# Two product buffers of eleven fields with stores of 11, 11 and 10, four operand slots, and a first tile cut into 1, 2, 3, 4, 11, 11

## The chip, the cores and the metric

The kernel runs on one core of a Trainium2 chip. The metric is the device time of one execution in microseconds (us). Before the change it is 1271.4 us, the median of three runs (1271.17 to 1271.62). VectorE (DVE), GpSimd (POOL) and ScalarE (ACT) compute here; SyncE (SP) and ACT issue the transfers; TensorE is not used.

## What is computed

```python
r_inputs = normal(2048, 32, 64)                     # (samples, fields, embedding)
x   = inputs.reshape(-1, F, D)                      # F = 32, D = 64
xt  = transpose(x, (0, 2, 1))                       # (B, 64, 32)
had = einsum('bhd,bmd->bhmd', xt, xt)               # (B, 64, 64, 32)
had = had.reshape(B, F, D, D)                       # (B, 32, 64, 64)
iu, ju = triu_indices(D, k=1)                       # 2016 pairs, column over row
V   = had[:, :, iu, ju]
return V.reshape(B, -1)                             # (2048, 32 * 2016) float32
```

For each sample, 32 blocks ("fields" in the kernel) of 2016 products of two inputs are written: 64,512 numbers, 258,048 bytes a sample, 528.48 MB in all. The input is 16.78 MB. Nothing is summed; each output number is one multiplication.

## The kernel before

The batch of 2048 samples is cut into TILES = 16 tiles of P = 128 samples, one sample in each partition. A tile of input (even_odd, 8 KB in each partition) is loaded whole into one of SLOTS = 10 operand slots. Its output, 32 fields of 8064 bytes in each partition, is produced in units. A unit is a run of fields (8 in all tiles but the first; in the first 2, 6, 8, 8, 8): it is computed into one of BUFFERS = 2 product buffers and then stored by one transfer whose rows are the unit's fields of one sample, contiguous on both sides (8 x 8064 = 64,512 bytes in each partition). Units are numbered c = 0 to 64 through all tiles, and unit c uses buffer c % 2.

In each unit DVE computes the rows 0 to 31 of the triangle (the helper at L129, 1520 products in a field) and POOL the rows 32 to 62 (L154, 496 products in a field). Each does so with 17 instructions whose length grows with the number of fields in the unit; their number does not. DVE takes its first operand from even_twice, a copy in PSUM of the even rows of the tile, written twice side by side by ACT (L100, L101), two tiles deep.

Five programs run side by side, each in its written order, and are tied by semaphores:

- ACT issues the loads of the first SLOTS tiles (L94), runs one small copy that brings in its table (L107), and then for each tile t waits for its load and for DVE to be through with tile t - 2, makes the two copies, and issues the load of tile t - 2 + SLOTS once POOL is also through with tile t - 2.
- DVE waits at a tile's first unit for the copies, and at every unit from c = 2 on for the store of unit c - 2 to have landed, since the buffer is the same.
- POOL waits at a tile's first unit for the load, and at every unit for the same store.
- SP waits until DVE and then POOL are through with unit c and issues its store (L174). At the end it waits for all stores (L185).

So the order of the work around the change is set by the two product buffers: unit c is computed while unit c - 1 is being stored, and can't begin before unit c - 2 has landed.

Of the kernel before, what the change touches and what calls it, by code (L numbers as in the profile page):

```python
# [1 line left out]

# [4 lines left out]
MULT = mybir.AluOpType.mult  # L7

P = 128
SLOTS = 10  # L10
BUFFERS = 2
DOUBLED = 2
GROUP = 8
PAD = 8
DOUBLED_PAD = 32
FIRST_GROUPS = (2, 6, 8, 8, 8)


def interleaved(*runs):
# [19 lines left out]
def build(nc: bass.Bass, x_dram: bass.AP, out_dram: bass.AP):  # L39
    batch, F, two, D = x_dram.shape  # L40
# [7 lines left out]
    W = H - 1  # L48
    assert F == D and out_dram.shape[1] == F * PAIRS

    first_plan, f = [], 0
    for k in FIRST_GROUPS:
        first_plan.append((f, f + k))
        f += k
    plan = [(f, f + GROUP) for f in range(0, F, GROUP)]
    assert first_plan[-1][1] == F
    UNITS, FIRST_UNITS = len(plan), len(first_plan)

    upper = interleaved((0, D // 2 + 1), (D // 2 + 1, D))
# [8 lines left out]
    with ExitStack() as ctx:  # L68

        even_odd = ctx.enter_context(nc.sbuf_tensor("even_odd", [P, SLOTS, STRIDE], F32))  # L70

        even_twice = ctx.enter_context(nc.psum_tensor("even_twice", [P, DOUBLED, DOUBLED_STRIDE], F32))
        warm = ctx.enter_context(nc.sbuf_tensor("warm", [P, PAD], F32))
        products = [ctx.enter_context(nc.sbuf_tensor(f"products{b}", [P, GROUP * PAIRS], F32))
                    for b in range(BUFFERS)]

        sbuf_pads_set = ctx.enter_context(nc.semaphore("sbuf_pads_set"))
        psum_pads_set = ctx.enter_context(nc.semaphore("psum_pads_set"))
        x_loaded = [ctx.enter_context(nc.semaphore(f"x_loaded{s}")) for s in range(SLOTS)]
        act_warm = ctx.enter_context(nc.semaphore("act_warm"))  # L80
# [11 lines left out]
        def _(act):  # L92
            def load(t):
                act.dma_start(even_odd[:, t % SLOTS, 0:F * H], x_tiles[t]).then_inc(x_loaded[t % SLOTS], 16)  # L94

            def double(t):
                fields = even_odd[:, t % SLOTS, 0:F * H].rearrange("p (f two d) -> p f two d", two=2, d=D)
                even = fields[:, :, 0, :]
                twice = even_twice[:, t % DOUBLED, 0:F * W].rearrange("p (f w) -> p f w", w=W)
                nc.scalar.copy(twice[:, :, 0:D - 1], even[:, :, 1:D]).then_inc(even_doubled, 1)  # L100
                nc.scalar.copy(twice[:, :, D - 1:W], even).then_inc(even_doubled, 1)  # L101

            for t in range(SLOTS):
                load(t)
# [5 lines left out]
            for t in range(TILES):  # L110
                act.wait_ge(x_loaded[t % SLOTS], 16 * (t // SLOTS + 1))
                if t >= DOUBLED:
# [91 lines left out]
```

## Time and profile before

| | |
|---|---|
| median of three runs | 1271.4 us |
| the profiled execution | 1273.87 us |
| its span, first to last instruction | 1272.0 us |
| DVE busy | 895.8 us (70%), 1107 instructions |
| POOL busy | 730.9 us (57%), 1110 instructions |
| ACT busy | 32.2 us (3%), 34 instructions |
| transfers | 545.43 MB, mean 429 GB/s over the span |
| stores | 63 of 8064 KB, one of 6048 KB, one of 2016 KB |
| loads | 16 of 1024 KB |

The span is 1.9 us shorter than the time of the same execution, and 0.6 us longer than the median of the three runs. "DMA share" in the rows is the mean busy share of the 16 DMA engines; a packet is counted where it begins, so that over a stretch as short as a packet (some 2.4 us for a row of 64,512 bytes) it can stand well above or below 1.

### The profile page before, as it was taken

To read this page: it belongs to the slowest core of one execution; us is meant where nothing else is said; L and a number is where in the kernel's file an instruction comes from. 1 tells how busy PE (TensorE), PEld (TensorE's weight loads), DVE (VectorE), ACT (ScalarE), POOL (GpSimd) and SP (SyncE) were. 2 spreads that over 40 slices of the span, in tenths; PEclk is the share of its full clock that TensorE was granted. 3 is DMA by queue.
4 is the path that set the end of the run, shared out by engine and by line. 5 is a ranking of instruction groups with operands and counts; after the bars stand their busy time and mean duration, and the time that the engine had idled before them with its cause. 6 is when DMAs were issued, how large, how long until landed. Compare 5 with 4: busy or idle time off the path is not lost.

```text
span 1272.0 us, 2471 instructions
## 1 busy us (share of the span) xinstructions
DVE 895.8 (70%) x1107; ACT 32.2 (3%) x34; POOL 730.9 (57%) x1110
## 2 busy tenths in 40 slices
DVE  6766858768586675866866866866866866866862
ACT  1000000000000000000000000000000000000000
POOL 6564746647466473655655654655655654755651
DMA  9999999999999999999999999999999999999998
GB/s 381 448 425 437 432 441 424 438 433 428 419 430 430 439 422 423 428 424 446 428 424 444 430 424 422 448 428 422 449 426 424 448 426 425 448 424 426 449 422 365
DMA packets 11684, 545.43 MB, mean 429 GB/s; under 512 B 1296, under 2 KB 1296, under 8 KB 1296
## 3 DMA queue, kind: packets, MB, share of 16 engines
q1 hardware_dynamic: 9360, 528.49, 96.2%
q10 hardware_dynamic: 2304, 16.78, 3.2%
q14 instruction: 20, 0.16, 0.0%
HBM read 16.78 MB, written 528.48 MB: 429 GB/s over the span
## 4 chain that ended last, share of the span: by engine, by line
DMA 62%; DVE 36%; ACTq 0%; issue 0%; ACT 0%; DVEq 0%
DMA out_dram<-products 62%; DVE products L129 36%; ACTq L94 0%; ACT even_twice L101 0%; ACT even_twice L100 0%; DVEq L68 0%; ACT warm L107 0%; ACT L107 0%; DVEq L138 0%
## 5 line engine op out<-in xcount | busy, mean ns | idle before, releaser
L129 DVE TENSOR_TENSOR products<-even_twice,even_odd 128x976 f32<-128x976 f32 (+18 forms) x1105 | 895.7, 887 | 351.0 <-DMA out_dram<-products 342.5
L154 POOL TENSOR_TENSOR products<-even_odd 128x112 f32<-128x112 f32 (+17 forms) x1105 | 730.5, 707 | 513.7 <-DMA out_dram<-products 508.8
L100 ACT COPY even_twice<-even_odd 128x992 f32<-128x992 f32 x16 | 15.8, 988 | 1058.8 <-DVE products L129 1058.8
L101 ACT COPY even_twice<-even_odd 128x1024 f32<-128x1024 f32 x16 | 16.1, 1009 | 0.0
L107 ACT ACT_TABLE_LOAD x1 | 1.3, 1283 | 6.0 <-issue 6.0
L132 DVE MEMSET even_twice<- 128x32 f32 x2 | 0.1, 85 | 0.8 <-PEq L197 0.8
L156 POOL MEMSET even_odd<- 128x80 f32 x1 | 0.2, 165 | 0.3 <-POOLq L197 0.3
L197 POOL MEMSET const-float32-0.0<- 128x1 f32 x1 | 0.1, 98 | 0.2 <-issue 0.2
L107 ACT COPY warm<-even_odd 128x8 f32<-128x8 f32 x1 | 0.2, 197 | 0.0
L197 POOL MEMSET const-uint8-127<- 128x1 uint8 x1 | 0.1, 102 | 0.0
L197 POOL MEMSET const-bfloat16-1.0<- 128x1 bf16 x1 | 0.1, 101 | 0.0
L197 POOL MEMSET const-float32-1.0<- 128x1 f32 x1 | 0.1, 98 | 0.0
## 6 DMA issues: line engine op xcount, KB each, us to landing
out_dram<-products SPq DMA_DIRECT2D x63, 8064.0 KB, 24.0
even_odd<-x_dram ACTq DMA_DIRECT2D x16, 1024.0 KB, 25.4
out_dram<-products SPq DMA_DIRECT2D x1, 6048.0 KB, 21.3
out_dram<-products SPq DMA_DIRECT2D x1, 2016.0 KB, 12.7
```

The costliest lines, as they stand in the source:

```text
L100: nc.scalar.copy(twice[:, :, 0:D - 1], even[:, :, 1:D]).then_inc(even_doubled, 1)
L101: nc.scalar.copy(twice[:, :, D - 1:W], even).then_inc(even_doubled, 1)
L107: nc.scalar.copy(warm[:, :], even_odd[:, 0, F * H:F * H + PAD]).then_inc(act_warm, 1)
L129: return nc.vector.tensor_tensor(place(buffer, k, i, m), first, second, MULT)
L132: nc.vector.memset(even_twice[:, s, F * W:F * W + DOUBLED_PAD], 0.0).then_inc(psum_pads_set, 1)
L154: return nc.gpsimd.tensor_tensor(place(buffer, k, i, m), first, second, MULT)
L156: nc.gpsimd.memset(even_odd[:, :, F * H:STRIDE], 0.0).then_inc(sbuf_pads_set, 1)
L197: nc = bacc.Bacc("TRN2", target_bir_lowering=False, num_devices=1)
```

## The change

The product buffers hold eleven fields in place of eight (88,704 bytes in each partition). A tile is stored in units of 11, 11 and 10 fields in place of four units of 8. The first tile is cut into 1, 2, 3, 4, 11 and 11 fields in place of 2, 6, 8, 8, 8. There are four operand slots in place of ten, so four loads are issued ahead and twelve in the course of the run, in place of ten and six. The number of units falls from 65 to 6 + 15 x 3 = 51.

```diff
-SLOTS = 10
+SLOTS = 4
 BUFFERS = 2
 DOUBLED = 2
-GROUP = 8
+GROUP = 11
 PAD = 8
 DOUBLED_PAD = 32
-FIRST_GROUPS = (2, 6, 8, 8, 8)
+FIRST_GROUPS = (1, 2, 3, 4, 11, 11)
+GROUPS = (11, 11, 10)
...
-    first_plan, f = [], 0
-    for k in FIRST_GROUPS:
-        first_plan.append((f, f + k))
-        f += k
-    plan = [(f, f + GROUP) for f in range(0, F, GROUP)]
-    assert first_plan[-1][1] == F
+    def groups(sizes):
+        ends = list(accumulate(sizes))
+        assert ends[-1] == F and max(sizes) <= GROUP
+        return [(end - k, end) for end, k in zip(ends, sizes)]
+
+    first_plan, plan = groups(FIRST_GROUPS), groups(GROUPS)
     UNITS, FIRST_UNITS = len(plan), len(first_plan)
```

## Rows read from the trace of the kernel before

**Rows 1.** The page, DMA busy share in tenths over 40 slices of the span.
```profile
DMA  9999999999999999999999999999999999999998
```
**Rows 2.** The waits: who waited for whom, us in total, times, longest.
```profile
DVE products L129 <- DMA out_dram<-products: 342.5, 63, 8.2
```
**Rows 3.** Windows: stretch, length, busy of each engine, clock, DMA share, GB/s.
```profile
27.00:68.00 41.00, 27.80 (x35) 0.00 (x0) 22.58 (x35) 1.00 1.02 438
584.00:660.00 76.00, 55.84 (x68) 1.93 (x2) 45.47 (x68) 1.00 1.00 433
```
**Rows 4.** Timeline near 620 us: start, us, engine, line, instructions [idle before].
```profile
621.92 13.98 DVE L129 TENSOR_TENSOR products<-even_twice,even_odd 128x1008 f32<-128x1008 f32 x17 [5.03 <-DMA out_dram<-products]
621.97 11.41 POOL L154 TENSOR_TENSOR products<-even_odd 128x496 f32<-128x496 f32 x17 [7.62 <-DMA out_dram<-products]
```
**Rows 5.** Chain that ended last, in order: start, us, what.
```profile
9.42 4.40 DVE products L129 x17
...
81.76 27.02 DMA out_dram<-products
...
320.03 28.24 DMA out_dram<-products
...
479.81 28.12 DMA out_dram<-products
...
597.93 23.96 DMA out_dram<-products
...
635.93 24.56 DMA out_dram<-products
...
1171.02 24.64 DMA out_dram<-products
```
**Rows 6.** Windows of the last microseconds.
```profile
1266.00:1268.00 2.00, 0.00 (x0) 0.00 (x0) 0.00 (x0) 1.00 0.23 97
1268.00:1270.00 2.00, 0.00 (x0) 0.00 (x0) 0.00 (x0) 1.00 0.07 32
```
**Rows 7.** Timeline of the start.
```profile
0.73 5.22 ACTq L94 DMA_DIRECT2D even_odd<-x_dram  x10
5.78 13.69 POOL L154 TENSOR_TENSOR products<-even_odd 128x124 f32<-128x124 f32 x34 [4.88 <-DMA even_odd<-x_dram]
5.99 1.28 ACT L107 ACT_TABLE_LOAD   x1 [5.99 <-issue]
7.38 0.98 ACT L100 COPY even_twice<-even_odd 128x992 f32<-128x992 f32 x1
9.42 15.08 DVE L129 TENSOR_TENSOR products<-even_twice,even_odd 128x252 f32<-128x252 f32 x34 [8.47 <-ACT even_twice L101]
```
**Rows 8.** Windows of the start.
```profile
0.00:27.00 27.00, 15.61 (x37) 5.18 (x6) 14.42 (x40) 1.00 0.92 372
1.20:1.70 0.50, 0.00 (x0) 0.00 (x0) 0.00 (x0) 1.00 0.00 0
1.70:2.20 0.50, 0.00 (x0) 0.00 (x0) 0.00 (x0) 1.00 0.76 164
3.00:12.00 9.00, 2.58 (x10) 5.18 (x6) 6.22 (x20) 1.00 1.00 419
16.00:18.50 2.50, 2.50 (x5) 0.00 (x0) 2.50 (x7) 1.00 0.87 265
```
**Rows 9.** Windows around the store issued at 362.30 us.
```profile
362.30:363.05 0.75, 0.00 (x0) 0.00 (x0) 0.00 (x0) 1.00 0.20 86
363.05:363.40 0.35, 0.00 (x0) 0.00 (x0) 0.00 (x0) 1.00 5.20 2212
```
**Rows 10.** DMA queues from 28 to 550 us: packets, MB, share of 16 engines.
```profile
q1 hardware_dynamic: 3805, 216.57, 96.2%
q10 hardware_dynamic: 1162, 8.41, 3.8%
q14 instruction: 8, 0.07, 0.0%
```
**Rows 11.** DMA queues from 550 to 1240 us.
```profile
q14 instruction: 12, 0.10, 0.0%
```

More of the change, by code:

```diff
@@ L1 @@
 from contextlib import ExitStack
+from itertools import accumulate
 import concourse.bass as bass
```

## The prediction, made before the changed kernel was timed

> **What bounds the kernel now.** I read the DMA line of the page first. It is at nine tenths or more in 39 of 40 slices [rows 1]. The compute engines have room: DVE sat idle 342.5 us in 63 waits, all for stores to land [rows 2]. The windows say how full the wire is: from 584 to 660 us, one tile without a load, the DMA share is 1.00 and the rate 433 GB/s [rows 3]. The timeline gives the slack: DVE computes a unit in 13.98 us and then waits 5.03 us [rows 4], so a store is issued 5 us before the one ahead of it has landed. The chain alternates DVE work of 14.0 us and a store of 23.96 us [rows 5]: 38.0 us for two units of eight fields, 2.374 us a field. That looks like a chain bound by latency, but the 24 us hold 5 us of queueing behind the store ahead; the wire sets 38.0. The last windows show a tail: from 1266 us the share is 0.23, then 0.07, which is one engine of sixteen [rows 6]. That last engine sets every landing, and so the chain.
>
> So the time is the bytes at the steady rate plus the time in which the wire is idle. Larger units change no bytes. What counts is idle wire in the ramp, what the moved loads cost where they now stand, and what longer rows cost.
>
> **Steady state, edit by edit.** DVE: 17 instructions take 4.40 us for two fields [rows 5] and 13.98 us for eight [rows 4], so a unit of k fields takes 1.2 + 1.6k us (the first two units, 2 and 6 fields, took 15.08 us together [rows 7]; this gives 15.2). Eleven fields: 18.8 us; ten: 17.2. POOL: 13.69 us for units of 2 and 6, 11.41 for 8 [rows 4, 7], so 2.3 + 1.14k: 14.8 us for eleven. The wire needs 11 x 2.374 = 26.1 us and 23.7. The tightest place is eleven fields computed behind a store of ten: 23.7 - 18.8 = 4.9 us of slack, the 5.0 of now; elsewhere 7.3 and 8.9. The wire stays full, so units of 11, 11, 10 gain nothing there and lose nothing. Cost 0, hidden by the store in flight; without that cover it would be at once what exceeds it.
>
> Rows of stores grow from 64,512 to 88,704 bytes. The loads' packets show what small packets cost: q10 moved 8.41 MB in 3.8% of 16 x 522 us, 317 us, or 0.309 us for 8192 bytes; q1 216.57 MB in 96.2%, or 0.304 us for as much [rows 10]. So a packet costs about 5 ns beyond its bytes (1 to 9 with the rounding). No row shows a packet longer than 64,512 bytes. If none can be, each row falls into two: 8 more packets on each engine in each of 47 large units, 376 in all. At 5 to 9 ns that is 2 to 3 us; I take 3. Bounds: 0 (a row stays one packet, or the fewer stores give it back) and 7 (twice the dearest packet). The bytes and their order on each engine are unchanged, which excludes a large gain.
>
> The Trainium skill (DMA: Bandwidth & Descriptors, How a descriptor splits into AXI transactions) has a rule against this change: a descriptor that does not start on a 256-byte boundary pays beats that it does not use. 64,512 is 252 x 256, so every large store now starts aligned; 88,704 is 346.5 x 256, and of the six half rows of a tile four would start off it. By the rule that is about 16 beats of some 8,060, or 0.2% of 1,192 us: 2.4 us more. No row here shows it, as all packets now are aligned; with it the time would be 1294.
>
> **Fewer instructions.** 51 units in place of 65 issue 22% fewer. The chain's plain store takes 23.96 us, but five in the second half take 24.56 to 24.94 [rows 5], 3.9 us more in sum, in a stretch with 12 packets of the instruction queue [rows 11]: 0.32 us each. With 20 in the run (8 and 12 [rows 10, 11]) at 22% fewer: -1.3 us (0 if that isn't the cause).
>
> **Six loads moved.** Each slot is refilled when tile t - 2 is through and needed two tiles later, 150 us; so nobody waits for a load. But they leave the start and run beside stores. Six stores in the first half of the chain, those beside a load, took 27.02 to 28.24 us (first 81.76, last 479.81) in place of 23.96 [rows 5]: 3.05, 3.5, 3.6, 4.3, 3.45 and 4.15 more, 22.0 in sum, and about 20.1 without the instruction packets: 3.35 us a load. Ahead of the stores a load of 1.049 MB takes 2.5 us (419 GB/s [rows 8]). Moved, each costs 0.85 more: 6 x 0.85 = +5.1 us. Bounds 0 (it costs its bytes) and 7 (all 3.67).
>
> **The ramp.** This is the large term. Today ten loads (10.5 MB, 25 us) fill the wire while the first units are computed. From 0 to 27 us the mean is 372 GB/s, 10.04 MB, worth 23.2 us at 433: 3.8 us lost, 1.7 of it before the first packet; from 27 to 68 us the rate is 438, nothing lost [rows 3, 8]. After it, step by step:
> - Load 0 lands at 5.8 as now (POOL starts at 5.78 [rows 7]). ACT issues 4 loads, not 10, so the table load (1.28) ends near 4.2, and the copies start at 5.8 in place of 7.38. DVE starts 2.04 us later, as from 7.38 to 9.42 [rows 7]: at 7.8, 1.6 earlier.
> - Four loads, 4.19 MB, end near 12.5. A packet follows its issue by 1.0 us: first load 0.73, share 0 to 1.70 [rows 7, 8]; store at 362.30, share 0.20 until 363.05 and then 5.20 [rows 9]. I take 0.45 us from the last packet to the landing, an estimate from the tail (data until some 1271, span to 1272).
> - Unit 0 (1 field): DVE 7.8 to 10.6, POOL 5.8 to 9.2. Data joins the loads, done 15.2, landed 15.6.
> - Unit 1 (2): DVE to 15.0, data 16.0 to 20.8, landed 21.2.
> - Unit 2 (3): DVE 15.6 to 21.6, data 22.6 to 29.7, landed 30.2.
> - Unit 3 (4): DVE to 29.2, data 30.2 to 39.7.
> - Unit 4 (11) needs unit 2's buffer: DVE 30.2 to 49.0, data from 50.0. The wire is idle from 39.7 to 50.0, 10.3 us.
> - Unit 5: DVE to 67.8, unit 4's data ends at 76.1: full from here.
>
> By 50.0 us 4.19 + 10.32 = 14.51 MB have moved, 33.5 us at 433: 16.5 us lost, 12.7 more than now. One addition: when the first store joins the loads, the rate falls to 265 GB/s for 2.5 us [rows 8], 1 us lost. Here it would delay unit 0's landing, thus units 2 and 4: +1.0 (0 to 3). Ramp: +13.7.
>
> **Sum.** 1272.0 + 13.7 + 5.1 + 3.0 - 1.3 = 1292.5 us of span; the median of now is 0.6 below its span, so 1292.
>
> **Rivals.**
> 1. Only the ramp counts: moved loads cost their bytes and packets are free. 1272.0 + 12.7 - 1.3 - 0.6 = 1283. For it: all bytes cross the wire either way, and a mean share of 1.00 leaves little to explain. Against it: six stores of 27.0 to 28.2 us.
> 2. Longer rows are slower on the wire than two short ones: at 1% over 1,192 us it is 12 us, 1304. For it: no row shows such rows. Against it: 8 KB packets lose but 1.6%.
> 3. The other side: the chain is bound by latency, with 5.0 us fixed in each store (24.0 - 19.0). Then two units take 18.8 + 26.1 + 5.0 = 49.9 us for 22 fields, 2.27 a field; over 502 fields 53 us are won, and 1292 - 53 = 1239. Its place is the wait of DVE for its buffer, and it decides from any DMA share clearly below 1 in the steady stretch. For it: the chain is all stores and DVE, 63 waits. Against it: share 1.00; it would need 455 GB/s. The Trainium skill (DMA: Bandwidth & Descriptors, Anatomy of one DMA) has some 2.0 us fixed in each transfer; 14 transfers fewer would be 28 us, 1264. The trace disagrees for stores that overlap: 8.258 MB in 19.0 us leave no 2 us.
> 4. The ramp does not open: the early smaller units keep the wire busy and unit 4 finds cover, so that 1.6 us of earlier start balance the rest: 1271 to 1273. Against it: no transfer is left to issue from 39.7 to 50.0.
>
> **How the numbers follow.** Forecast (1287 to 1298) 0.62; rival 1 (to 1287) 0.18; rival 2 (above 1298) 0.13; rival 3 0.04; rival 4 0.03. The predicted time is the likeliest, 1292. Range: low end ramp 12.7 alone less 1.3, 1283; high end ramp 15.7, loads 7, rows 7, 1301. Within 0.2% (2.5 us) is what counts as no change: 0.03; faster 0.04; slower 0.93.
>
> **What would show it.** Right: DVE starts at 7.8; the windows show a DMA share near 0 from about 40 to 50 us, ended by unit 4's store; stores in the steady stretch that take 31.0 us from issue to landing (eleven behind ten: 26.1 + 4.9 of slack), 33.4 (eleven behind eleven) and 32.6 (ten behind eleven), share 1.00; twelve stretches of a tile with 3.3 us over 76.0. Wrong: a steady tile without load that takes other than 76 us (rival 2 above, rival 3 below), tiles with a load at 78.5 (rival 1), no gap at 40 us (rival 4), or more q1 packets than 17 an engine in a large store.

## The result, and the profile after

The changed kernel takes 1287.34 us (median of four runs, 1287.16 to 1287.48) against 1271.51 us before: ratio 1.0116, 95% interval [1.0104, 1.0129], 15.8 us slower. The time lies in the stated range (1283 to 1301) and at the very edge of the forecast's own case (1287 to 1298), 4.7 us below the 1292 that was named. The profiled execution took 1287.35 us with a span of 1285.5, so it is a typical one.

The page of the changed kernel, against [rows 1] and [rows 10, 11]: DMA share in tenths over 40 slices, GB/s, packets, and then the queues (packets, MB, share).

```profile
DMA  8699999999999999999999999999999999999998
GB/s 356 295 430 442 412 446 424 428 434 436 431 435 426 436 436 425 440 421 441 427 433 439 420 438 417 445 421 441 425 427 430 436 421 440 419 432 430 443 421 372
...
q1 hardware_dynamic: 13360, 528.49, 95.5%
q10 hardware_dynamic: 2304, 16.78, 3.1%
q14 instruction: 16, 0.13, 0.0%
```

Only the first two slices (64 us) show a hole; from the third on the wire is as full as before. 13,360 packets less 51 x 16 completions are 12,544: 4 x 128 rows in one packet and 47 x 128 rows in two. So each row of 88,704 and of 80,640 bytes is indeed cut in two. Each of the 16 engines carries 784 data packets; in the kernel before it carries 520 (65 stores of 128 rows). That is 264 more. The instruction queue brings 16 packets in place of 20.

The ramp in the chain that ended last (start, us, what), where before stood [rows 5, 7]:

```profile
7.72 2.85 DVE products L131 x18
...
10.57 5.00 DMA out_dram<-products
...
15.60 6.00 DVE products L131 x17
...
21.61 8.53 DMA out_dram<-products
...
30.16 18.79 DVE products L131 x17
...
48.97 29.20 DMA out_dram<-products
```

and in the windows (stretch, length, busy of each engine, clock, DMA share, GB/s), against [rows 8]:

```profile
15.20:16.00 0.80, 0.40 (x1) 0.00 (x0) 0.36 (x1) 1.00 0.76 323
20.80:22.50 1.70, 1.70 (x6) 0.00 (x0) 1.57 (x5) 1.00 0.25 109
39.70:49.90 10.20, 10.20 (x11) 0.00 (x0) 10.20 (x14) 1.00 0.06 26
49.90:77.00 27.10, 17.72 (x17) 1.93 (x2) 9.73 (x13) 1.00 0.99 419
```

The chain was forecast as 7.8, 10.6, 15.6, 21.6, 30.2, 49.0 and is 7.72, 10.57, 15.60, 21.61, 30.16, 48.97. Unit 3's four fields are on the wire until 39.7 us; unit 4's eleven are computed until 48.9; in between the share is 0.06. That is the ten microseconds.

The steady state without loads, timeline of DVE (idle before each unit in brackets), against [rows 4]:

```profile
1158.45 17.18 DVE L131 TENSOR_TENSOR products<-even_twice,even_odd 128x1260 f32<-128x1260 f32 x17 [7.90 <-DMA out_dram<-products]
...
1184.76 18.77 DVE L131 TENSOR_TENSOR products<-even_twice,even_odd 128x1386 f32<-128x1386 f32 x17 [9.13 <-DMA out_dram<-products]
...
1208.53 18.78 DVE L131 TENSOR_TENSOR products<-even_twice,even_odd 128x1386 f32<-128x1386 f32 x17 [5.00 <-DMA out_dram<-products]
```

Eleven fields take 18.8 us and ten 17.2, as worked out. The slack is uneven now: 5.0 us where eleven fields are computed behind a store of ten, 7.9 and 9.1 elsewhere. Three stores of the same stretch from issue to landing, and the window of 600 us in the middle of the run:

```profile
1050.41 31.19 DMA out_dram<-products
...
1098.83 32.92 DMA out_dram<-products
...
1150.57 34.09 DMA out_dram<-products
```

```profile
433.00:1033.00 600.00, 410.15 (x384) 15.46 (x16) 320.79 (x383) 1.00 1.00 431
```

They were forecast as 31.0 (eleven fields behind ten), 32.6 (ten behind eleven) and 33.4 (eleven behind eleven), with a share of 1.00.

### The profile page after: what moved, and what is told of

It reads as the page before. It is cut to its first block, busy times and chain, and to the rows that moved or that the text cites. A ratio compares the mean times of both kernels' runs of the same rounds, so it can differ in the third digit from the quotient of the medians.

```text
span 1285.5 us, 1967 instructions
## 1 busy us (share of the span) xinstructions
DVE 879.1 (68%) x869; ACT 32.4 (3%) x34; POOL 696.1 (54%) x872
## 3 DMA queue, kind: packets, MB, share of 16 engines
q1 hardware_dynamic: 13360, 528.49, 95.5%
## 4 chain that ended last, share of the span: by engine, by line
DMA 62%; DVE 35%; ACT 0%; issue 0%; DVEq 0%; ACTq 0%
DMA out_dram<-products 62%; DVE products L131 35%; DMA even_odd<-x_dram 0%; ACT even_twice L102 0%; ACT even_twice L103 0%; DVEq L70 0%; DVEq L142 0%; DVEq L140 0%; ACTq L113 0%
## 5 line engine op out<-in xcount | busy, mean ns | idle before, releaser
L131 DVE TENSOR_TENSOR products<-even_twice,even_odd 128x880 f32<-128x880 f32 (+37 forms) x867 | 879.0, 1090 | 372.2 <-DMA out_dram<-products 365.4
L156 POOL TENSOR_TENSOR products<-even_odd 128x154 f32<-128x154 f32 (+36 forms) x867 | 695.8, 850 | 552.0 <-DMA out_dram<-products 547.0
L102 ACT COPY even_twice<-even_odd 128x992 f32<-128x992 f32 x16 | 15.8, 989 | 1065.6 <-DVE products L131 1063.7
L109 ACT ACT_TABLE_LOAD x1 | 1.3, 1283 | 2.8 <-issue 2.8
```

Source lines behind the costliest of these rows:

```text
L109: nc.scalar.copy(warm[:, :], even_odd[:, 0, F * H:F * H + PAD]).then_inc(act_warm, 1)
L131: return nc.vector.tensor_tensor(place(buffer, k, i, m), first, second, MULT)
L156: return nc.gpsimd.tensor_tensor(place(buffer, k, i, m), first, second, MULT)
```

## The experiments

The ramp is read straight off the trace. What was not clear is the other 3 us, where 6.8 were forecast (loads +5.1, rows +3.0, instructions -1.3; the ramp's own addition of 1.0 stands apart). Theory A is the prediction's: a load beside stores costs 0.85 us more than ahead of them. Theory B, the rival: it costs its bytes, 2.5 us, wherever it stands.

**Four slots alone**, units as before.

```diff
-SLOTS = 10
+SLOTS = 4
```

> The kernel before with four operand slots in place of ten and nothing else changed: units of 2, 6, 8, 8, 8 and then 8, 8, 8, 8. Ramp, worked out as in the prediction: DVE starts at 7.7, unit 0 (2 fields) is computed at 12.1, its data ends at 17.9; unit 1 (6 fields) is computed at 22.9, its data starts at 23.9, and the wire is full from there. 6.26 MB by 23.9 us are 14.45 us at 433 GB/s, so 9.4 us are lost in place of 3.8: +5.6. Theory A (a load beside stores costs 0.85 us more than ahead of them): six loads more run beside stores, +5.1, so 1271.4 + 10.7 = 1282.1 us. Theory B (a moved load costs its bytes and nothing more): 1277.0 us.

Measured: 1285.66 us (1285.62 to 1285.70), ratio 1.0111 [1.0095, 1.0126]. Both theories miss. The hole is where it should be (17.9 to 23.9 us at a share of 0.29), yet 14.2 us are lost in place of 5.6 or 10.7. Taken alone, the smaller edit costs nearly as much as the whole change.

```profile
17.90:23.90 6.00, 6.00 (x11) 0.00 (x0) 6.00 (x11) 1.00 0.29 121
```

**The changed kernel with the old cut of the first tile.**

```diff
-FIRST_GROUPS = (1, 2, 3, 4, 11, 11)
+FIRST_GROUPS = (2, 6, 8, 8, 8)
```

> The changed kernel with the first tile cut into 2, 6, 8, 8, 8 again; four slots, buffers of eleven and units of 11, 11, 10 stay. If the ramp is the large term, its loss falls from 16.5 to 9.4 us and the time from 1287.3 to 1280.2 us; if the idle wire of the ramp were given back later, it would stay near 1287. Against the run with four slots alone this one differs only in the units after the first tile (47 in place of 64 units of 8 in all, longer rows cut in two, a fifth fewer instructions): the predicted +3.0 for the rows and -1.2 for the instructions would put it 1.8 us above that run; if longer rows cost nothing, it lies 1 us below.

Measured: 1282.01 us (1281.85 to 1282.25). The ramp's cut is worth 5.3 us of the 7.1 expected, so most of the idle wire in the ramp is not given back later. Part of the rest is a second hole that the expectation left out: here the first unit of eleven fields (18.8 us of DVE, store issued at 96.69) is computed behind a store of eight (19.0 us of wire). By the sum of the prediction, 1.45 us from DVE's end of one unit to full use of the wire, that leaves an estimated 18.8 + 1.45 - 19.0 = 1.3 us idle. The window shows it:

```profile
95.50:97.50 2.00, 1.16 (x3) 0.00 (x0) 0.00 (x0) 1.00 0.15 65
```

But the run lies 3.65 us below four slots alone: with the same ramp and the same twelve late loads, units of 11, 11, 10 are better than units of 8, although their rows are cut.

**Both kernels without their late loads.** The loads of tiles from SLOTS on are left out, and their waits. ACT and POOL then wait for the first load of a slot only.

```diff
-                u = t - DOUBLED + SLOTS
-                if t >= DOUBLED and u < TILES:
-
-                    act.wait_ge(lower_computed, len(lower) * first_unit(t - DOUBLED + 1))
-                    load(u)
...
```

> The kernel before without its six late loads: tiles 10 to 15 are computed from what the slots already hold, so their input isn't read. Theory A (3.35 us for each load beside stores): 1271.4 - 20.1 = 1251.3 us. Theory B (2.5 us each, their bytes): 1256.4 us.

> The changed kernel without its twelve late loads: tiles 4 to 15 are computed from what the slots already hold, so their input isn't read. Theory A (3.35 us each): 1287.3 - 40.2 = 1247.1 us. Theory B (2.5 us each): 1257.3 us. What is left beside the kernel before without its late loads is then the ramp and the longer rows.

Measured: 1256.39 us (1256.38 to 1256.69) and 1257.10 us (1256.95 to 1257.23). Six loads cost 1271.48 - 1256.39 = 15.1 us, 2.5 each; twelve cost 1287.34 - 1257.10 = 30.2 us, 2.5 each. Theory B in both kernels, to a tenth: moving a load has no price of its own in either. What is left between the two is 0.71 us. If the ramp is worth the 12.7 us of the prediction, less 15.0 for six loads that are never issued, 3.0 us are left for longer rows and fewer instructions together. That is a remainder; what the rows cost is measured further down.

**What was wrong with the price read from the trace.** A second profile of the kernel before, unchanged.

> The kernel before, unchanged, for a second profile of it: the one that the prediction was read from took 1273.9 us, 2.4 more than the median. If late loads were dearer in that execution alone, five tiles with a load show 79.3 us here in place of 79.8, and tiles without stay at 76.4; if the 2.4 us lie elsewhere, the tiles with a load stay at 79.8.

Measured: 1272.10 us (1271.10 to 1275.28), profiled execution 1271.58. DVE's start in the chain at the same two units, four tiles with a load apart; first the execution that the prediction was read from, then the second:

```profile
226.36 13.99 DVE products L129 x17
...
545.92 13.99 DVE products L129 x17
...
1233.67 13.52 DVE products L129 x16
```

```profile
225.10 13.99 DVE products L129 x17
...
542.68 13.99 DVE products L129 x17
...
1231.21 13.52 DVE products L129 x16
```

79.89 us a tile there and 79.40 here. Over the six tiles with a load that is the better part of the 2.4 us by which the first execution was slower than the median (1273.87 against 1271.4).

That explains 0.5 of the 0.85 us. The run without late loads explains the rest. At the same units it shows

```profile
220.12 13.99 DVE products L124 x17
...
526.22 13.99 DVE products L124 x17
...
1215.90 13.53 DVE products L124 x16
```

Its tiles take 306.10 / 4 = 76.5 us, while the prediction counted the extra over stores of 23.96 us, which is 76.0 a tile, and took only 0.3 us a load off for instruction packets. Against 76.5 a load costs 3.4 us in the first execution and 2.9 in the second. And some of it comes back: the nine tiles behind the last load take 687.75 and 688.53 us where the run without late loads takes 689.68, so 1.9 and 1.1 us less. Over the whole span the second execution is 1269.8 - 1254.5 = 15.3 us longer, 2.5 a load. So the rows were right for their execution, but the landing of a store beside a load is not the price of the load.

**What four slots alone lose.** The last engine's landing releases DVE, and DVE's end issues the next store. Theory C puts the price of late loads on how long a load is spread out between the packets of stores; theory E on the short slack. The first edit issues each store in PIECES transfers (the waits for a store then count 16 x PIECES):

```diff
-                sp.dma_start(out_tiles[t][:, f0 * PAIRS:f1 * PAIRS],
-                             products[buffer][:, 0:(f1 - f0) * PAIRS]).then_inc(unit_stored[buffer], 16)
+                step = (f1 - f0) * PAIRS // PIECES
+                for a in range(0, PIECES * step, step):
+                    sp.dma_start(out_tiles[t][:, f0 * PAIRS + a:f0 * PAIRS + a + step],
+                                 products[buffer][:, a:a + step]).then_inc(unit_stored[buffer], 16)
```

> The kernel before with four operand slots (run a1_slots4), and each store issued as two, one for each half of the columns: rows of 32,256 bytes in place of 64,512, all aligned. In a1_slots4 a tile with a load took 3.2 us more than one without, in the changed kernel 2.65 (landing of the last engine). Theory C (a load costs more the longer it is spread out between store packets, one of its 8 packets behind each): halves cut the spread, so twelve loads save 12 x 0.5 = 6 us, and 32 more packets on an engine in each tile at 8 ns cost 4 us: 1285.7 - 2 = 1283.7 us. Theory D (the spread does not matter, what matters is the unit's length): 1285.7 + 4 = 1289.7 us.

Measured: 1286.32 us (1286.06 to 1286.47), 0.7 above four slots alone; the kernel before took 1272.70 us beside this run and 1271.48 beside the other, so the two times agree within what the kernel before varies. It lies between the two numbers, which were worked out with 8 ns a packet. It is read again below, with the packet's measured price.

A shorter DVE, with the wire left alone:

```diff
-                        multiply(t, fields, c % BUFFERS, i, m).then_inc(upper_computed, 1)
+                        done = fields if t == 0 or step < len(upper) - 6 else (fields[0], fields[0] + 1)
+                        multiply(t, done, c % BUFFERS, i, m).then_inc(upper_computed, 1)
```

> The kernel before with four operand slots (a1_slots4, 1285.7 us), and from the second tile on the last six of DVE's 17 instructions in a unit compute one field in place of eight, so that part of the output is left out. The number of instructions, the waits, the transfers and the ramp are the same. A unit takes DVE some 10.6 us in place of 14.0, POOL's 11.4 then sets it, and the store is issued 7.6 us before the one ahead has landed in place of 5.0. Theory E (a load costs 3.2 us beside units of eight and 2.65 in the changed kernel because the slack of 5 us is short: an engine that falls behind delays the issue of the next store for all): tiles with a load fall to 79.2 us, 12 x 0.5 = 6 us, 1280 us. Theory F (the slack has nothing to do with it): 1285.7 us.

> The kernel before with DVE's last six instructions of a unit cut to one field as in d1_slots4_short_dve (part of the output is left out). Theory E: six late loads, 6 x 0.5 = 3 us less, 1268.5 us, and less scatter between runs. Theory F: 1271.5 us. Rival 3 of the prediction (each store holds 5 us of fixed time and the chain is DVE plus store): 2.6 us less in every second unit's chain, 32 x 2.6 = 83 us less, 1188 us.

Measured: 1279.77 us (1277.82 to 1282.19), 5.9 below four slots alone, and 1271.46 us (1271.07 to 1273.43) beside 1272.01 of the kernel before, ratio 0.9999 [0.9989, 1.0008]. So with four slots theory E comes out (6 us expected; the four executions lie 3.5 to 7.8 us below), and with ten there is nothing to win. The third rival of the prediction, a chain bound by latency, falls with the second run: DVE computes a unit in 10.95 us in place of 13.98, and the time stays. In its trace the chain runs through POOL (11.4 us a unit), and the store behind it takes 26.5 us in place of 24.0: a store issued 2.6 us earlier lands no earlier.

In the traces with four slots: DVE in four slots alone, and then with the short DVE, at the same two units, nine tiles with a load apart:

```profile
259.43 13.97 DVE L129 TENSOR_TENSOR products<-even_twice,even_odd 128x1008 f32<-128x1008 f32 x17 [7.99 <-DMA out_dram<-products]
...
977.81 13.97 DVE L129 TENSOR_TENSOR products<-even_twice,even_odd 128x1008 f32<-128x1008 f32 x17 [7.91 <-DMA out_dram<-products]
```

```profile
258.95 10.96 DVE L129 TENSOR_TENSOR products<-even_twice,even_odd 128x1008 f32<-128x1008 f32 x17 [9.86 <-DMA out_dram<-products]
...
972.48 10.96 DVE L129 TENSOR_TENSOR products<-even_twice,even_odd 128x1008 f32<-128x1008 f32 x17 [9.92 <-DMA out_dram<-products]
```

They take 718.38 us and 713.53: 79.8 and 79.3 a tile. The changed kernel shows in its chain

```profile
238.92 18.79 DVE products L131 x17
...
874.33 18.79 DVE products L131 x17
...
1031.60 18.79 DVE products L131 x17
...
1184.76 18.79 DVE products L131 x17
```

eight tiles with a load in 635.41 us, 79.4 a tile, and two without in 153.16, 76.6. With 7.9 and 9.1 us of slack at two of its three units it behaves like the short DVE, at full work. A shorter DVE also reads and writes less, and the runs don't separate this from the slack. Nor is the slack the only thing in which the changed kernel differs: its packets are shorter too, and the halves bear on that.

**What a packet costs.** The kernel before without its late loads, each store issued in 7 or in 8 pieces (the edit of the halves, PIECES = 7 and 8).

> The kernel before without its late loads (run a3_before_no_reload, 1256.4 us; tiles 10 to 15 computed from what the slots hold), each store issued as seven, of 1/7 of the columns: rows of 9216 bytes, 36 x 256, all aligned. 6 x 32 = 192 more packets on an engine in a tile, 3072 in the run. At 5 ns a packet: 1256.4 + 15 = 1272 us; at 8 ns 1281 us; at 0 ns 1256 us.

> As b2_sevenths with each store issued as eight: rows of 8064 bytes, 31.5 x 256, so every second one starts 128 bytes off a 256-byte boundary. 512 packets on an engine more than with seven. If alignment costs nothing, it is 2.6 us (5 ns) to 4.1 us (8 ns) above b2_sevenths. The Trainium skill (DMA: Bandwidth & Descriptors, How a descriptor splits into AXI transactions) lets a row that starts 128 bytes off pay 4 beats that it does not use: 4 in each 504 beats, 0.8% of 1,215 us, 10 us more, so 12 to 14 us above b2_sevenths.

Measured: 1289.12 us (1288.94 to 1289.31) and 1296.88 us (1296.71 to 1297.10).

```profile
q1 hardware_dynamic: 65520, 528.51, 98.6%
```

```profile
q1 hardware_dynamic: 74880, 528.52, 98.7%
```

Less 16 completions a transfer, these are 58,240 and 66,560 data packets, 3640 and 4160 on an engine where the kernel before has 520. So seven pieces add 3120 (the 3072 of the expectation leave out that the first tile has five units), and they cost 32.7 us: 10.5 ns each with all that comes with them (six more completions and issues a unit), more than the 5 to 9 ns read from the queue shares. One more piece brings 520 packets and 7.8 us. At 10.5 ns 5.5 us are the packets; some 2.3 us are left for every second row starting 128 bytes off a 256-byte boundary. The Trainium skill (DMA: Bandwidth & Descriptors, How a descriptor splits into AXI transactions) would have 10 us there, by the estimate above; even the whole 7.8 us are less, and beside the price of the packets these runs show about a quarter of it.

The same price shows in the rows of the changed kernel. Twelve tiles of the kernel before without its late loads, then twelve of the changed kernel without its own:

```profile
220.12 13.99 DVE products L124 x17
...
1139.36 13.99 DVE products L124 x17
```

```profile
233.04 18.78 DVE products L126 x17
...
1154.34 18.79 DVE products L126 x17
```

919.24 us and 921.30, which is 76.60 and 76.78 a tile. A tile has 32 data packets on an engine in the one and 48 in the other: 0.17 us for 16 packets, 10.7 ns each if the packets are the whole of the difference, and 2.6 us over 15 tiles.

**The halves again.** They add 520 packets on an engine, at 10.5 ns 5.5 us, and the time rose by 0.7. With that price theory C asks for 1285.2 us and theory D for 1291.2; measured are 1286.3. So an estimated 4.8 us were won, of the 6 of theory C. The trace agrees: DVE starts at 258.81 and 976.75 us, nine tiles with a load apart, and at 1014.87 and 1245.57, three without. That is 79.8 and 76.9 a tile, so a load adds 2.9 us, where it adds 3.3 in four slots alone (76.5 without, between 1015.84 and 1245.47), 2.7 with the short DVE and 2.8 in the changed kernel. Shorter packets lower the extra of a late load as the longer slack does. The changed kernel has both (packets of 44,352 bytes in place of 64,512), and which of the two serves it is not shown.

**The late loads in one.** The input is laid out so that a partition's tiles stand side by side, and tiles 10 to 15 come in one load. The six refills of the kernel before and their waits go.

```diff
...
+                late = TILES - SLOTS
+                if t == late + DOUBLED - 1:
+                    act.wait_ge(lower_computed, len(lower) * first_unit(late))
+                    act.dma_start(even_odd[:, 0:late, :], x_dram[:, SLOTS:TILES]).then_inc(x_loaded[SLOTS], 16)
...
```

> The kernel before with its six late loads issued as one, of tiles 10 to 15 into slots 0 to 5, once tile 5 is through: the input is laid out with a tile's 8224 bytes (pad included) side by side in each partition, so the load's rows are 49,344 bytes, 8 packets on an engine in place of 48. Theory C: the load is spread over 8 store packets once, not six times; what six loads cost beyond their bytes (0.5 to 0.9 us each) is paid once: 1271.4 - 2.5 to - 4 = 1267.5 to 1269 us. If loads cost only their bytes: 1271.4 us.

Measured: 1272.00 us (1271.50 to 1272.18) against 1272.70 of the kernel before (1271.04 to 1275.28), ratio 0.9991 [0.9982, 1.0000]. No gain that can be told, though the scatter of the kernel before is gone. As late loads cost their bytes already, there was nothing to save. None of these versions that computes the whole output beats the kernel before.

## Why the prediction was right, and where its steps were off

- **The direction and the large term.** That the wire sets the time, that units of eleven gain nothing in the steady state, and that the ramp opens a hole of ten microseconds held: DVE's starts and the landings of the ramp came within 0.1 us, and the hole in the windows ends with unit 4's store, as named. The 12.7 us for the ramp rest on this; as a time the ramp was measured only in part, by the old cut (5.3 us and the 1.3 of its second hole, of 7.1). Rival 3 (latency) is refuted by the share of 1.00 and by the short DVE, rival 4 by the hole. The Trainium skill (DMA: Bandwidth & Descriptors, Anatomy of one DMA) gives the 2.0 us of rival 3 for transfers issued from GpSimd, while these stores are issued by SP; 14 transfers fewer gained nothing that can be seen here. Rival 2 (rows slower by 1%) would lengthen a tile by 0.8 us; it is 0.17.
- **The ramp's addition of 1.0 us** (a dip when the first store joins the loads, from [rows 8]) did not come: unit 0's store took 5.00 us from 10.57 and landed as the sum without it has it. In the kernel before the first store met a queue of ten loads. Here it met the last 0.26 MB of four, and from 11.6 to 14.6 us the rate is 423 GB/s, where it had been 265.
- **Six loads moved, +5.1 us: this step failed.** Measured by leaving loads out, the term is 0 in both kernels. The 3.35 us a load was read off stores beside loads in one execution [rows 5]. Three things were in it: that execution had dear loads (0.5 us a load over a second profile), the stores were held against 23.96 us, 76.0 a tile, where tiles in the run without late loads take 76.5, and 1 to 2 us of the extra came back in the tiles behind. The prediction took the loads of that one execution for those of the median, which was 0.6 us below its span. The term's lower bound, 0, was the right value.
- **Longer rows, +3.0.** The size came out, from a wrong count and a wrong price. 376 counts the second packets of 47 large units but not that fourteen stores fewer save 8 packets each: the page of the profile gives 264 more. And the price, read from loads of 8192 bytes as 5 to 9 ns, is 10.5. 264 x 10.5 ns = 2.8 us, and the tiles show 2.6. That these errors cancel is luck. By the Trainium skill (DMA: Bandwidth & Descriptors, How a descriptor splits into AXI transactions) the prediction estimated 2.4 us more for rows off a 256-byte boundary, 0.16 us a tile. With packets at 10.5 ns the 0.17 us measured leave little room for it.
- **Fewer instructions, -1.3** (its own factors give 1.4). The count fell as forecast, 20 packets to 16. No run measures the gain by itself, and the balance leaves nothing for it.
- **The sum.** 12.7 + 0 + 2.8 = 15.5, measured 15.8. The forecast had 20.5; without the loads, the dip and the instructions it would have been within a microsecond. The time lies 0.3 us inside the forecast's own case, but for the loads it was rival 1 (only the ramp, 1283) that was right, with the rows wrong. The range was wide enough because it kept both ends.
- **A sign that came true and misled.** The tiles with a load take 79.4 us, 3.4 over 76.0, as named. But the tiles without one take 76.6 and not 76.0, and leaving the loads out gives 2.5 each.
- **What the prediction did not see.** It took the load's extra as a price of the load, the same everywhere. Four slots with units of eight lose 14.2 us, 8.6 beyond the ramp; 5.9 go with a shorter DVE, and by the estimate above 4.8 with halved packets. The changed kernel has a longer slack, which the prediction computed (7.3 and 8.9 us) and set to zero worth, and shorter packets. What is left of the 8.6, how the two causes share it, and why ten slots with the same 5 us of slack do not suffer (2.5 us a load by removal, no gain from a shorter DVE), stay open.

## What to carry to other kernels

Where the wire is full, count idle wire, and look for it in the ramp: with two buffers, unit n + 1 must be computed within the transfer of unit n, so a jump from 4 to 11 fields leaves a hole that can be worked out to a tenth of a microsecond beforehand; so does a smaller one where the unit gets larger than the one being stored. Loads issued far ahead are also what fills the ramp, so fewer slots are paid there, while a late load is paid by its bytes. Before a price of half a microsecond is multiplied by twelve, see whether the profiled execution was a typical one, and measure the price, and the base that it is held against, by leaving the thing out. Count packets in both kernels before you price the difference.

## What the runs showed of the hardware

- A row of 88,704 bytes goes out as two packets, one of 64,512 as one. A packet costs some 10.5 ns beyond its bytes with its share of completions and issues, over 3120 packets on an engine (32.7 us), and 10.7 ns in the longer rows of the changed kernel (0.17 us for 16 a tile).
- Rows that start 128 bytes off a 256-byte boundary, half of all rows, cost some 2.3 us more in 1297, and no more than 7.8 whatever the packets cost.
- A load of 1.049 MB beside stores costs 2.5 us of the run in both kernels, by leaving six and twelve out; tiles with a load are 2.8 to 3.4 us longer than tiles in a run without, and in the kernel before the nine tiles behind the last load are 1.1 to 1.9 us shorter together.
- The kernel before scatters by 4.7 us between executions (1270.95 to 1275.65), the changed one by 0.3 in four executions, the one with all late loads in one by 0.7. A second profile showed tiles with a load 0.5 us shorter than the first; in tiles without one the two agree (76.4 and 76.5).
